# A Mamba block and a gated feed-forward on one core: TensorE's tiles spread over all sixteen states, and the state sum by pairs with accumulating DMAs

## The edit

TensorE goes through sixteen states like the other engines, each with its tiles and its down products, given by tables (`TILE_SLOT`, `DOWN_SLOT`; a slot of 16 or more falls into the next unit). Tiles run in slots 8 to 21, down products in slots 14 to 28, the other products between them. The tanh and the two products of a tile come one state after the tile's own state. PSUM banks are dealt anew: two for tiles (three before), one for all down products, one for everything else. The last four weight reloads, which no tile reads, are left out. The sum over states: GpSimd adds two states of a pair, and a DMA issued by GpSimd adds the pair's sum into `acc`; only the last pair is added into `acc` by GpSimd.

```diff
-TILE_SLOT = tuple(7 + k * 9 // HT for k in range(HT))
-TILE_BANK = (0, 1, 2)
-DOWN_BANK = (1, 3)
-TURN_BANK = (2, 0)
-ROWS_BANK = 3
+TILE_SLOT = (8, 9, 10, 11, 12, 13, 13, 14, 15, 15, 16, 17, 18, 19, 20, 21)
+DOWN_SLOT = ((14, 15, 15, 16, 16, 17, 17, 18, 18, 19, 19, 20, 20, 21, 22, 22),
+             (24, 24, 24, 25, 25, 25, 26, 26, 26, 27, 27, 27, 28, 28, 28, 28))
+TILE_BANK = (0, 1)
+DOWN_BANK = 2
+TURN_BANK = 3
...
+        def due(slots, u, n, inside):
+            now = [(u - 1, k) for k, s in enumerate(slots) if s == n and (inside or 0 <= u - 1 < UNITS)]
+            return now + [(u - 2, k) for k, s in enumerate(slots) if s == n + NST and (inside or 0 <= u - 2 < UNITS)]
...
-            def project_in(u, i):
+            def project_in(u, i, turns):
                 pe.wait_ge(ctx_loaded, 16 * (u + 1))
-                wait(pe, conv_step, 2 * (TAPS - 1) * u + (TAPS - 1) * i)
-                if i == 0 and (not isinstance(u, int) or u >= 3):
-                    pe.wait_ge(out_ready, 2 * (u - 3) + 1)
+                if turns and i == 0:
+                    pe.wait_ge(x2_ready, 2 * (u - 1))
+                elif turns:
+                    pe.wait_ge(xlow_ready, 2 * (u - 1))
+                elif i == 0:
+                    wait(pe, dt_read, 2 * u)
+                else:
+                    wait(pe, conv_step, 2 * (TAPS - 1) * u + TAPS - 1 if u > 0 else 0)
...
-            def transpose_y(v):
-                pe.wait_ge(yg_ready, v + 1)
-                wait(pe, gu_ready, HT * v)
-                for t in range(TT):
-                    for et in range(ET):
-                        mm = nc.tensor.transpose(ps[TURN_BANK[t]][:, et * P:(et + 1) * P],
-                                                 gate[:, et, t * P:(t + 1) * P], ident[:])
-                    mm.then_inc(yt_done, 1)
-            def transpose_norm(v):
-                for t in range(TT):
-                    pe.wait_ge(xh_ready, 2 * v + t + 1)
-                    for k in range(DT):
-                        mm = nc.tensor.transpose(ps[TURN_BANK[t]][:, k * P:(k + 1) * P], rows[:, t, k * P:(k + 1) * P],
-                                                 ident[:])
-                    mm.then_inc(xht_done, 1)
-            def down(w, t, tiles):
-                for tile in tiles:
-                    pe.wait_ge(gu_ready, HT * w + max(tile, HT - 3 if t == 0 else 0) + 1)
-                    if t == 1 and tile == 0:
-                        pe.wait_ge(dt_read, 2 * min(w + 3, UNITS) if isinstance(w, int) else 2 * (w + 3))
-                    mm = nc.tensor.matmul(ps[DOWN_BANK[t]][:], gu[:, tile, t * P:(t + 1) * P], wd[:, tile, :],
-                                          start=(tile == 0), stop=(tile == HT - 1))
-                    if tile == HT - 1:
-                        mm.then_inc(down_done, 1)
-            def feed(v, tile, prepares):
+            def transpose_y(v, t):
+                if t == 0:
+                    pe.wait_ge(yg_ready, v + 1)
+                    pe.wait_ge(dt_read, min(2 * (v + 2), 2 * UNITS) if isinstance(v, int) else 2 * (v + 2))
+                else:
+                    pe.wait_ge(x2_ready, 2 * v + 1)
+                for et in range(ET):
+                    mm = nc.tensor.transpose(ps[TURN_BANK][:, et * P:(et + 1) * P],
+                                             gate[:, et, t * P:(t + 1) * P], ident[:])
+                mm.then_inc(yt_done, 1)
+            def transpose_norm(v, t, prepares):
+                pe.wait_ge(xh_ready, 2 * v + t + 1)
+                if t == 1:
+                    pe.wait_ge(xlow_ready, 2 * v + 1)
+                elif prepares:
+                    pe.wait_ge(conv_step, (TAPS - 1) * (2 * (v + 2) + 1))
+                for k in range(DT):
+                    mm = nc.tensor.transpose(ps[TURN_BANK][:, k * P:(k + 1) * P], rows[:, t, k * P:(k + 1) * P],
+                                             ident[:])
+                mm.then_inc(xht_done, 1)
+            def down(w, t, tile):
+                pe.wait_ge(gu_ready, HT * w + tile + 1)
                 if tile == 0:
+                    wait(pe, out_ready, 2 * w + t)
+                mm = nc.tensor.matmul(ps[DOWN_BANK][:], gu[:, tile, t * P:(t + 1) * P], wd[:, tile, :],
+                                      start=(tile == 0), stop=(tile == HT - 1))
+                if t == 1 or tile == HT - 1:
+                    mm.then_inc(down_done, 1)
+            def feed(v, tile):
+                if tile == 0:
                     pe.wait_ge(xlow_ready, 2 * (v + 1))
-                elif tile == 1 and prepares:
-                    pe.wait_ge(conv_step, 2 * (TAPS - 1) * (v + 3))
-                elif tile == 1:
-                    pe.wait_ge(out_ready, 2 * (v - 1) + 1)
-                elif tile > 2:
-                    pe.wait_ge(gu_ready, HT * v + tile - 2)
+                wait(pe, gu_ready, HT * v + tile - 1)
                 pe.wait_ge(wlow_loaded[tile % LOWS], 16 * (HT // LOWS * v + tile // LOWS + 1))
-                bank = ps[TILE_BANK[tile % 3]]
+                bank = ps[TILE_BANK[tile % 2]]
...
-                if downs:
-                    down(u - 2, 0, range(HT))
-                if turns:
-                    transpose_y(u - 1)
-                if downs:
-                    down(u - 2, 1, range(4))
-                if prepares:
-                    project_in(u + 1, 0)
-                if downs:
-                    down(u - 2, 1, range(4, 12))
-                if prepares:
-                    project_in(u + 1, 1)
-                if downs:
-                    down(u - 2, 1, range(12, HT))
-                if turns:
-                    transpose_norm(u - 1)
-                    if not inside and u == 1:
-                        pe.wait_ge(high_made, HT)
-                        pe.wait_ge(wd_loaded, 16 * PAIRS)
-                for tile in range(HT):
-                    if turns:
-                        feed(u - 1, tile, prepares)
-                    if prepares and tile == 3:
+                for n in range(NST):
+                    if turns and n in (1, 2):
+                        transpose_y(u - 1, n - 1)
+                    if prepares and n in (3, 7):
+                        project_in(u + 1, (n - 3) // 4, turns)
+                    if turns and n in (5, 6):
+                        transpose_norm(u - 1, n - 5, prepares)
+                    if prepares and n == 9:
                         project_x(u + 1)
-                    if prepares and tile in (5, 7):
-                        project_dt(u + 1, (tile - 5) // 2)
+                    if prepares and n in (10, 11):
+                        project_dt(u + 1, n - 10)
+                    for v, tile in due(TILE_SLOT, u, n, inside):
+                        if not inside and v == 0 and tile == 0:
+                            pe.wait_ge(high_made, HT)
+                        feed(v, tile)
+                    for t in range(TT):
+                        for w, tile in due(DOWN_SLOT[t], u, n, inside):
+                            if not inside and w == 0 and t == 0 and tile == 0:
+                                pe.wait_ge(wd_loaded, 16 * PAIRS)
+                            down(w, t, tile)
...
-                if tile == 0:
-                    wait(act, down_done, 2 * v)
-                nc.scalar.activation(gu[:, tile, :], ps[TILE_BANK[tile % 3]][:, 0:L], ACT.Tanh, scale=0.5
+                if not isinstance(v, int) or v > 0:
+                    act.wait_ge(down_done, (HT + 1) * (v - 1) + tile + 2)
+                nc.scalar.activation(gu[:, tile, :], ps[TILE_BANK[tile % 2]][:, 0:L], ACT.Tanh, scale=0.5
                                      ).then_inc(tanh_ready, 1)
...
+                    for v, tile in due(tuple(s + 1 for s in TILE_SLOT), u, n, inside):
+                        tanh_gate(v, tile, inside or v < UNITS - 1 or tile < HT - LOWS)
+                    if prepares and n in (3, 7):
+                        take_in(u + 1, 1 - h, (n - 3) // 4)
+                    if turns and n == 4:
                         norm_y(u - 1, 1 - h)
-                    if turns and n == 5:
-                        take_norm(u - 1)
-                    if prepares and n in (4, 6):
-                        take_in(u + 1, 1 - h, (n - 4) // 2)
-                    if prepares and n == 7:
+                    if turns and n in (5, 6):
+                        take_norm(u - 1, n - 5)
+                    if prepares and n == 8:
                         tanh_u(u + 1)
-                    if scans and n == 8:
+                    if scans and n == 9:
                         norm_z(u, h, b)
                         tanh_z(u)
-                    if prepares and n == 9:
+                    if prepares and n == 10:
                         take_rows(u + 1)
                         start_acc(u + 1, 1 - h)
-                    if prepares and n in (10, 11):
-                        soften(u + 1, 1 - h, n - 10)
+                    if prepares and n in (11, 12):
```

(161 more changed lines are left out.)

## The program it belongs to

```python
# cross-attention by a selective scan: hidden = ctx_1024, z = layernorm(x)
x = einsum('ed,bld->bel', in_proj_w, hidden)              # 256 -> 512 channels
u = silu(depthwise_conv(x, conv_w, 4 taps) + conv_b)
x_dbl = einsum('ke,bel->bkl', x_proj_w, u)                # 16 ranks, 16 B, 16 C
delta = softplus(einsum('er,brl->bel', dt_proj_w, dt_lo) + dt_proj_b)
state = state * exp(delta * A) + (delta * u) * B          # scan over 512 tokens, 16 states
y = sum over states of state * C;  y = (y + D * u) * silu(z)
x = x + y
# feed-forward: 512 -> 2048 -> 512
h = layernorm(x)
out = x + einsum('bsh,dh->bsd', silu(gate(h)) * up(h), w_down)
```

## The kernel as it stood

| | before |
|---|---|
| time, median of 3 (us) | 1006.84 (1004.01 to 1008.18) |
| profiled execution, its own time (us) | 1009.28 |
| its span (us) | 1007.5 |
| busy PE, DVE, ACT, POOL (us) | 738.9, 760.5, 442.1, 665.3 |
| granted TensorE clock, mean | 0.869 |
| share of the chain that ended last | DVE 32%, PE 28%, issue 18%, ACT 9%, POOL 9% |

### Profiler output for the unedited kernel

How to read it: one execution, slowest core, us unless ns; L and a number is a source line. 1 busy time by engine, 2 the same in 40 slices (tenths; PEclk the granted TensorE clock), 3 DMA queues, 4 the chain that set the end, 5 groups by cost and what they waited for, 6 DMA issues and landing times.

```text
span 1007.5 us, 12420 instructions
## 1 busy us (share of the span) xinstructions
PE 738.9 (73%) x3968; PEld 567.7 (56%) x3968; DVE 760.5 (75%) x1051; ACT 442.1 (44%) x1004; POOL 665.3 (66%) x294
## 2 busy tenths in 40 slices
PE   2301302797589887798689888888589888999998
PEld 2201101786259844786259844776259845974983
DVE  2489979878978796878977697879977699882220
ACT  2575743554345632554345633553346534431110
POOL 0649899666966698466866698476876699790000
PEclk9555555998899998989899889998899898999999
DMA  6583362346115621357115631366115532650520
GB/s 247 179 302 105 125 251 84 124 159 236 48 32 178 227 102 49 106 178 242 42 37 179 217 107 51 107 205 213 42 53 179 210 94 76 217 190 13 179 82 21
DMA packets 51731, 138.13 MB, mean 137 GB/s; under 512 B 6080, under 2 KB 6464, under 8 KB 51664
## 3 DMA queue, kind: packets, MB, share of 16 engines
q1 hardware_dynamic: 33808, 72.28, 21.5%
q10 hardware_dynamic: 17856, 65.02, 18.6%
HBM read 124.43 MB, written 12.85 MB: 136 GB/s over the span
## 4 chain that ended last, share of the span: by engine, by line
DVE 32%; PE 28%; issue 18%; ACT 9%; POOL 9%; DMA 2%; ACTq 1%; SPq 1%; DVEq 1%; POOLq 0%
PE ps L461 14%; PE ps L435 10%; DVE st L881 8%; DVE st L876 5%; DVE st L862 5%; POOL st L748 5%; POOL acc L758 3%; PE ps L377 3%; DVE gu L934 2%; ACT ps_da L605 1%; DVE gu L928 1%; DVE ps L823 1%; ACTq L625 1%; ACT gu L630 1%; DVE gate L889 1%
## 5 line engine op out<-in xcount | busy, mean ns | idle before, releaser
L748 POOL TENSOR_TENSOR st<-st,crow 128x1024 f32<-128x1024 f32 x128 | 319.2, 2494 | 206.6 <-ACT carry L612 105.1
L461 PE MATMUL ps<-xhigh,whigh 128*128 128x256 f32 x1024 | 304.8, 298 | 64.5 <-DVE gu L934 29.0
L758 POOL TENSOR_TENSOR acc<-acc,st 128x1024 f32<-128x1024 f32 x128 | 319.0, 2492 | 9.7
L605 ACT ACTIVATE ps_da<-delta,decay 128x255 f32<-128x255 f32 (+1 forms) x512 | 221.5, 468 | 218.7 <-DVE st L881 130.3
L461 PE MATMUL ps<-xlow,whigh 128*128 128x256 f32 x1024 | 299.9, 293 | 0.0
L461 PE MATMUL ps<-xhigh,wlow 128*128 128x256 f32 x1024 | 299.8, 293 | 0.0
L461 PEld LDWEIGHTS ps<-xhigh,whigh 128*128 128x128 f32 x1024 | 205.5, 201 | 76.2 <-issue 34.6
L435 PE MATMUL ps<-wd,gu 128*128 128x512 f32 x512 | 234.1, 614 | 5.3 <-DVE gu L934 5.3
L461 PEld LDWEIGHTS ps<-xlow,whigh 128*128 128x128 f32 x1024 | 205.5, 201 | 0.0
L461 PEld LDWEIGHTS ps<-xhigh,wlow 128*128 128x128 f32 x1024 | 204.6, 200 | 0.0
L881 DVE TENSOR_TENSOR_SCAN st<-ps_da,carry,st 128x256 f32<-128x256 f32 x256 | 174.5, 732 | 6.5 <-ACT ps_da L605 3.4
(11 more groups left out here) (70 smaller groups left out, 502.7 us busy)
## 6 DMA issues: line engine op xcount, KB each, us to landing
wlow<-low_parts ACTq DMA_DIRECT2D x124, 512.0 KB, 3.9
brow<-bc_rows SPq DMA_DIRECT2D x64, 256.0 KB, 3.5
crow<-bc_rows SPq DMA_DIRECT2D x64, 256.0 KB, 3.4
gu<-in_w_gu SPq DMA_DIRECT2D x10, 512.0 KB, 5.7
low_parts<-gu SPq DMA_DIRECT2D x10, 512.0 KB, 4.5
xch<-in_x SPq DMA_DIRECT2D x4, 1024.0 KB, 7.6
wd<-in_w_down SPq DMA_DIRECT2D x8, 512.0 KB, 5.4
x<-in_x SPq DMA_DIRECT2D x8, 512.0 KB, 4.9
```

The costliest lines, as they stand in the source:

```text
L461: mm = nc.tensor.matmul(bank[:, i * L:(i + 1) * L], weights, data[:, k, :], start=(k == 0 and m == 0), stop=(k == DT - 1 and m == 2))
L605: a = nc.scalar.activation(ps_da[i][:, e, 1 - h:], delta[h][:, et, 1 - h:], ACT.Exp, scale=decay[:, et, n:n + 1])
L748: nc.gpsimd.tensor_tensor(s[:], s[:], crow[n // 2 % 2][:, n % 2:n % 2 + 1, :].broadcast_to([P, ET, L]), ALU.mult).then_inc(scaled, 1)
L758: nc.gpsimd.tensor_tensor(acc[h][:], acc[h][:], st[n % SBUFS][:], ALU.add).then_inc(added, 1)
```

## Expected

No engine was taken as full: VectorE and TensorE wait for each other. From 1007 us, 63 us came off for VectorE's shorter wait in seven units and 6 us were added for the tail: 950 us, range 918 to 992.

## Timing with the edit

New time over old: 1.112, so slower.

The changed kernel takes 1119.64 us (median, 1117.66 to 1121.26), against 1007.51 us for the kernel before in the same comparison: 1.112 times as long, interval 1.110 to 1.115. It is slower by 112 us. One thing named with the change is no part of the difference: the last four weight reloads were left out in the kernel before too, and both pages count 124 of them.

The account below looks back on a forecast made before the run.

Parts of the forecast that it names:

- most of that wait should go: VectorE's wait before a tile's gate product, on ScalarE's tanh: 16 us of a unit's 20 us idle, to shrink mostly.
- The term that was mis-sized: VectorE's 112.5 us wait before the gate product, put in seven units; 9 us gained in each, 63 us in all.
- the coupling: In states 1, 2, 3 and 9 TensorE first waits for VectorE's same state, making tiles late; about 7 us a unit kept.
- The tail: 6 us forecast: At the kernel's end, TensorE's: six tiles and most down products of the unit before fall in, 6 us more.
- GpSimd's freed time: Pair sums take 56 of 128 GpSimd additions away, 140 us of busy time; counted as nothing for the kernel's time.
- the strongest way to the other side: DMAs hold odd state buffers, or TensorE's strict order delays VectorE in most states, 5 us a unit; about 1040 us; slower 0.09.

## Looking back

### Why the prediction was wrong

**The main cause.** The forecast was 950 us and the kernel takes 1120 us. All engines go through a unit's sixteen states in order, and in four of them (1, 2, 3 and 9) TensorE's new list puts a transpose or projection that waits for VectorE's last step of the same state ahead of the tile, the gate and up products of 128 hidden channels. That tile is then late for VectorE's next state. Moving the tiles ahead of these products, and nothing else, brought the time from 1119.6 to 1040.0 us. The trace shows where: VectorE's wait before the gate product of a tile, added up by the state in which VectorE waits (us a unit, mean of the seven units between the first and the last gating, which is VectorE's product of a unit's summed states with the gate of z):

| wait in VectorE's states | before | changed | tiles ahead | tiles ahead, ScalarE later |
|---|---|---|---|---|
| 2, 3, 4, 10 (each follows one of the four) | 0.7 | 16.8 | 4.4 | 0.3 |
| the other twelve | 10.6 | 13.4 | 12.8 | 11.9 |
| all sixteen | 11.3 | 30.2 | 17.2 | 12.2 |

Of the 13 us a unit that went with the new order, 12.4 us were in those four states. In states 1 and 9 TensorE's product waits for its data. In states 2 and 3, by the code, it waits for VectorE to read the one PSUM bank that the change leaves to all such products, where the transposes had two before; giving them a second bank was not tried. The change also took one of the tiles' three banks. TensorE's waits for the product that frees a tile's bank are 31.0 us in the seven units, 29.0 us before, so this does not show as a cause of the loss; no run put the third bank back.

**The step that failed: "most of that wait should go".** The prediction read VectorE's wait of 112.5 us for the tanh of a tile as a lack of distance between matmuls and tanh, and took it that sixteen states in place of nine, and a tanh one state later, would make the distance. The wait became 285.0 us. A state number in a table is no distance: the engine that is to run ahead must also be able to. TensorE could not, as the product at the head of those four states is released by the end of VectorE's state. Before, it ran most of its waiting products in one part of the unit and its tiles in another. In the other twelve states the wait did not go either: 13.4 us a unit, 10.6 before. Even with ScalarE's list mended too, at 975.0 us, the wait in the seven units is 85.5 us, against 79.4 before; in no run with the new tables did the sum of this wait fall. What holds these last 12 us a unit stays open.

**The term that was mis-sized.** The sum took all 112.5 us for the seven units, 16 us each, of which 9 us would go. The trace of the kernel before, cut at the first and the last gating, has 79.4 us there, 11.3 us a unit; the rest lies in the tail, where TensorE's work ends the kernel and VectorE's waiting costs nothing. So at most 79 us were to be had from this wait. And the coupling, which the prediction did see in just the four states 1, 2, 3 and 9, was priced at 7 us a unit; measured, the states behind them wait 16.8 us a unit. The price did not follow the delay: a late tile delays the end of VectorE's state and so the release of TensorE's next product, so that one state of the chain took 10.2 us, where the mean of before was 6.7. It also left out that TensorE comes back from many of these waits (not from all) at a lower clock; in the seven units the mean granted clock is 0.87, 0.91 before. The windows around one such wait show it (us; busy us of PE, PEld, DVE, ACT, POOL; clock; DMA share; GB/s):

```profile
512.00:515.30 3.30, 0.00 (x0) 0.00 (x0) 3.30 (x5) 1.88 (x5) 1.24 (x2) 1.00 0.55 199
515.30:518.90 3.60, 3.59 (x18) 3.60 (x19) 1.01 (x1) 0.00 (x0) 3.52 (x2) 0.55 0.03 7
518.90:522.00 3.10, 3.10 (x16) 1.86 (x14) 0.75 (x2) 0.38 (x1) 2.17 (x3) 0.98 0.47 109
```

After 3.3 us without a matmul the granted clock is 0.55, near the lower of its two levels (1.2 of 2.4 GHz), in the next 3.6 us, and the tile takes 4.20 us; at full clock in the tail a tile takes 2.87 us. That is 1.3 us more in a chain that was late already.

**The second coupling was not seen at all.** ScalarE too waits, in the states in which it takes the input projection and makes the tanhs of u and z, for the end of VectorE's or TensorE's same state, and the decays for VectorE's next scan stand behind these steps in its list. The taking of the projection waited 71.3 us in the changed kernel, 18.0 us before. With the three steps one state later on top of the tiles ahead, the time fell by 65 us more, to 975.0 us; without the tiles ahead the same move gave 22 us. With both, the unit takes 101.5 us, 6.3 us less than before, but not by way of the wait that the prediction counted on: in the seven units VectorE's wait for the high part of the normed rows (before `take_low`) is gone, 23.1 us before, and VectorE is busy 597.2 us, not 627.0. How much of the 6.3 us each of these gives was not tried.

**The tail: 6 us forecast, 23 us measured.** From the last gating to the end it was 99.3 us before and is 122.1 us after. Tiles of the next-to-last unit have fallen into it, each with its own waits at first. The chain from the last gating of the changed kernel (start, us, what):

```profile
996.98 1.23 DVE gate L909
998.25 0.66 PE ps L426 x4
998.91 2.89 PE ps L470 x24
...
1004.14 0.66 PE ps L426 x4
1004.80 2.87 PE ps L470 x24
...
1009.39 2.86 PE ps L470 x24
```

Five tiles of that unit still run behind the gating (L470), 14 us, where before all sixteen (L461) were done 9.5 us ahead of it, at 898.7 us, as the chain of the kernel before shows:

```profile
886.89 11.78 PE ps L461 x96
898.67 13.73 PE ps L435 x32
912.40 0.87 PE ps L414 x8
```

The rest is in waits between the transposes (between 1001.8 and 1004.1 us TensorE waits for tanh, gate product and addition) and a few more down products. No run took the tail apart. It remained in the fastest variant too (119.9 us), so spreading the tiles over the next unit is paid once at the end.

**What was right.** GpSimd's freed time was counted as nothing: the new sum alone in the kernel before gave 1004.4 us, 0.2% less, and its removal from the changed kernel 1120.7 us. The accumulating DMAs land in 5.5 us (median; the longest 10.7), within the two states of 6 to 7 us each allowed for them. The four states of the coupling were named rightly. And the strongest way to the other side that the prediction named, TensorE's strict order by state making VectorE wait, is what happened, though mainly behind four states and not in most; being slower was given 9 chances in 100, and this way 5 us a unit where 13.3 us came.

### What to carry to other kernels

In a software pipeline over several in-order engines, look at each list for an instruction that waits for the last step of another engine's same stage and has, behind it, something that this other engine wants early in its next stage; each such pair turns overlap into a round trip. Put the work for the next stage ahead of it, or take it one stage later; and check every engine, since such couplings can lie one behind the other: here mending the second gave 22 us alone and 65 us once the first was gone. Work moved into later stages comes out again at the end of the program, so count the tail.

### What the runs showed of the hardware

Some of VectorE's large products run at very different speeds from one kernel to the other. The gate of z (two inputs in SBUF, 128 x 1024), before and then after (line, engine, names, shapes, count | busy us, mean ns | idle before):

```profile
L842 DVE SCALAR_TENSOR_TENSOR gate<-tmp,gate 128x1024 f32<-128x1024 f32 x8 | 20.3, 2537 | 0.0
```
```profile
L857 DVE SCALAR_TENSOR_TENSOR gate<-tmp,gate 128x1024 f32<-128x1024 f32 x8 | 10.5, 1318 | 0.0
```

The input product of a state, another instruction of the same size but with one input in PSUM, takes 1211 and 1213 ns in the two. The Trainium skill, "SBUF — State Buffer", section "Who interferes with whom", says that a VectorE instruction with two SBUF inputs contends with a GpSimd instruction that reads SBUF, and that one with at most one SBUF input, outside certain modes, does not. The rows agree with that. Less GpSimd work was not what shortened the product: it took 1348 ns with the old sum in the changed kernel, and 2535 ns with the new sum in the kernel before. When the two engines meet decides, and that shifts with every change of the schedule: in the kernel before, the five gates of z that began while a GpSimd product was running took 3314 to 3355 ns, the other three 1219 or 1220 ns, although GpSimd began a product beside each of them.

The accumulating DMA of 512 KB landed in 5.5 us, the plain weight load of the same size, from HBM, in 3.9 us in the same run (medians). For its bytes it also occupies the DMA engines longer (queue, packets, MB, share of 16 engines):

```profile
q10 hardware_dynamic: 17856, 65.02, 17.0%
q0 software_dynamic: 8064, 29.36, 14.1%
```

q0 holds the accumulating DMAs, which go from SBUF to SBUF, q10 the weight loads. Per MB that is 0.48% against 0.26% of the engines' time, 1.8 times as much; whether the addition or the place of the data costs this was not tried. The Trainium skill, "DMA: Bandwidth & Descriptors", section "Anatomy of one DMA — SWDGE (gpsimd) path", gives 2.0 us and the bytes by 436 GB/s for one DMA on this path, an estimate of 3.2 us here; the measured 5.5 us is longer, beside other traffic.
